# Two graph layers on eight cores: every column tile by fp32 matmuls with the adjacency stationary, row sums moved to VectorE, eighteen tile slots

### Which function is being tuned?

```python
def L0(x, adj, W1, b1, W2, b2):
    h = (x @ W1.T + b1) @ W2.T + b2
    A = adj + eye(4096)
    r = A.sum(axis=1) ** -0.5
    return (r[:, None] * A * r[None, :]) @ h
def L1(x, adj, W, b):
    d = adj.sum(axis=1) ** -0.5
    return relu((d[:, None] * adj * d[None, :]) @ x @ W + b)
h = maximum(layernorm(x), 0)
x = x + L0(h, adj, W1, b1, W2, b2)
h = maximum(layernorm(x), 0)
x = x + L1(h, adj, W, b)
```

### What was edited?

All 28 column tiles other than those of group 7 are now "col": before, 10 were, and 18 were "colT". The steps "colT", "s", "sfold", "sred", "uh", "ul", "hi", "lo" and "psum" are gone, and accT, sacc and UH with them. Of the row sums of the tiles with c >= r, 32 are made by VectorE (17 before), 4 by TensorE (7 before) and none by GpSimd (12 before). Three tiles of row 0 are loaded ahead of x, and the groups of x are spread among the tiles up to row 2. There are 18 tile slots in place of 12, five of them in space that the second layer's operands take over; 83 tile loads in place of 89. ScalarE makes the copy "turned". The order in which the second layer takes the groups is new.

```diff
-SLOTS = 12
+SLOTS, MORE_SLOTS = 13, 5
 X_SLOTS = GROUPS // 2
 HI_RING = 4
 X_RING, Y_RING = 3, 3
-END_ORDER = (2, 5, 4, 6, 3, 1, 7, 0)
+END_ORDER = (0, 2, 3, 4, 6, 1, 5, 7)
 END_OF = {g: i for i, g in enumerate(END_ORDER)}
...
 PE_ORDER = """
-ones 0 4, ones 0 5, turn 0, ones 0 7, hidden 0, turn 1, deg 0, turn 2, ones 1 2, ones 1 3, hidden 1, row 1 0
-turn 3, ones 1 5, hidden 2, hidden 3, turn 4, colT 0 0, hidden 4, row 2 0, turn 5, deg 1, hidden 5, turn 6
-col 1 1, hidden 6, col 0 1, turn 7, row 2 1, hidden 7, deg 2, row 3 0, row 3 1, col 2 2, row 3 2, ones 3 7
-colT 0 2, deg 3, col 1 2, row 4 0, row 4 1, colT 3 3, row 4 2, colT 0 3, row 4 3, row 5 0, colT 1 3, deg 4
-colT 2 3, row 5 1, col 4 4, row 5 2, col 0 4, row 5 3, row 5 4, colT 1 4, deg 5, colT 2 4, row 6 0, colT 3 4
-row 6 1, col 5 5, row 6 2, row 6 3, colT 0 5, row 6 4, colT 1 5, row 6 5, row 7 0, colT 2 5, deg 6, colT 3 5
-row 7 1, col 4 5, row 7 2, col 6 6, row 7 3, row 7 4, colT 0 6, row 7 5, colT 1 6, row 7 6, colT 2 6, deg 7
-colT 3 6, sfold 0, sfold 1, colT 4 6, sfold 2, col 5 6, sfold 3, sfold 4, late 2, late 5, turn0 2, late 4
...
+ones 0 4, turn 0, turn 1, ones 0 6, hidden 0, hidden 1, turn 2, deg 0, ones 1 2, turn 3, hidden 2, hidden 3
+row 1 0, turn 4, col 0 0, hidden 4, ones 1 6, turn 5, deg 1, hidden 5, row 2 0, turn 6, col 1 1, hidden 6
+col 0 1, row 2 1, turn 7, hidden 7, deg 2, row 3 0, col 2 2, row 3 1, col 1 2, row 3 2, col 0 2, deg 3
+row 4 0, row 4 1, col 3 3, row 4 2, col 2 3, row 4 3, col 1 3, deg 4, col 0 3, row 5 0, col 4 4, row 5 1
+col 3 4, row 5 2, col 2 4, row 5 3, col 1 4, row 5 4, col 0 4, deg 5, row 6 0, row 6 1, col 5 5, row 6 2
+col 4 5, row 6 3, col 3 5, row 6 4, col 2 5, row 7 0, col 1 5, row 6 5, col 0 5, deg 6, row 7 1, row 7 2
+col 6 6, row 7 3, col 5 6, row 7 4, col 4 6, row 7 5, col 3 6, row 7 6, col 2 6, deg 7, col 1 6, col 0 6
+late 0, late 2, turn0 0, late 3, proj 0, turn0 2, late 4, proj 2, turn0 3, late 6, proj 3, turn0 4, late 1
...
 DVE_ORDER = """
-sum 0 2, stats 0, stats 1, stats 2, fold 0, stats 3, ubias 0, degA 0, stats 4, d0 0, scaleU 0, d1 0, s 0 0
-ubias 1, stats 5, sum 1 6, stats 6, ubias 2, ubias 3, stats 7, fold 1, ubias 4, sum 2 2, degA 1, sum 2 4, d0 1
-ubias 5, scaleU 1, d1 1, add 1 1, ubias 6, sum 2 7, add 0 1, fold 2, sum 3 4, degA 2, ubias 7, d0 2, scaleU 2
-s 0 2, d1 2, sum 3 6, add 2 2, fold 3, sum 4 4, add 0 2, degA 3, d0 3, scaleU 3, s 3 3, d1 3, add 1 2, s 0 3
-sum 4 5, sum 4 6, sum 4 7, s 1 3, add 0 3, s 2 3, fold 4, sum 5 5, degA 4, d0 4, scaleU 4, d1 4, sum 5 6
...
+sum 0 0, sum 0 1, sum 0 2, stats 0, sum 0 3, stats 1, sum 0 5, stats 2, stats 3, sum 0 7, ubias 0, ubias 1
+fold 0, sum 1 1, degA 0, stats 4, d0 0, sum 1 3, scaleU 0, ubias 2, stats 5, ubias 3, sum 1 4, sum 1 5
+add 0 0, d1 0, ubias 4, sum 1 7, fold 1, sum 2 2, degA 1, stats 6, d0 1, ubias 5, stats 7, scaleU 1, sum 2 3
+sum 2 4, sum 2 5, ubias 6, d1 1, add 1 1, add 0 1, sum 2 6, sum 2 7, fold 2, sum 3 3, ubias 7, degA 2, d0 2
+scaleU 2, sum 3 4, d1 2, add 2 2, sum 3 5, sum 3 6, add 1 2, sum 3 7, fold 3, add 0 2, degA 3, sum 4 4, d0 3
...
 LOAD_ORDER = """
-t 0 0 0, t 0 1 1, t 0 2 2, t 0 3 3, t 0 4 4, t 0 5 5, x 0, weights, x 1, t 0 6 6, x 2, t 0 7 7, x 3, t 1 1 5
-t 1 2 4, x 4, t 1 3 7, t 1 0 8, t 1 4 6, t 1 5 9, x 5, t 1 6 7, x 6, t 1 7 8, t 2 2 6, x 7, t 2 0 10, t 2 3 7
-t 2 4 0, t 2 5 8, t 2 1 10, t 2 6 9, t 2 7 11, t 3 3 0, t 3 0 5, t 3 4 8, t 3 1 1, t 3 5 10, t 3 6 11, t 3 2 5
...
+t 0 0 13, t 0 1 12, t 0 2 11, x 0, weights, t 0 3 10, x 1, t 0 4 9, t 0 5 8, x 2, t 0 6 7, x 3, t 0 7 0
+t 1 1 14, t 1 2 6, x 4, t 1 3 5, t 1 0 4, x 5, t 1 4 15, t 1 5 3, t 1 6 2, t 1 7 1, t 2 2 16, x 6, t 2 0 13
+x 7, t 2 3 4, t 2 4 1, t 2 5 0, t 2 1 13, t 2 6 7, t 2 7 14, t 3 3 2, t 3 0 12, t 3 4 17, t 3 1 14, t 3 5 13
...
-            sacc = sb("sacc", [P, OWN, GN], F32, early)
-            UH = sb("UH", [P, 2, 2, QB, HID], F32R, early)
-            folded = sb("folded", [P, GN], F32, early)
+            tiles = [sb(f"tiles{k}", [P, QB, GN], F32, early) for k in range(SLOTS)]
+            more_tiles = [sb(f"more_tiles{k}", [P, QB, GN], F32, early) for k in range(MORE_SLOTS)]
+        low = [sb(f"low{k}", [P, QB, GN], F32R) for k in range(SLOTS)]
         Yparts = sb("Yparts", [P, Y_RING, 2, QB, DF], F32R)
-        with ExitStack() as early:
-            tiles = sb("tiles", [P, SLOTS, QB, GN], F32, early)
-        low = sb("low", [P, SLOTS, QB, GN], F32R)
         hi = sb("hi", [P, HI_RING, 2, GN], F32R)
         U = sb("U", [P, N // P, UW])
         acc = sb("acc", [P, N // P, UW])
-        accT = sb("accT", [P, OWN, GN])
...
+        def slot(k):
+            return tiles[k] if k < SLOTS else more_tiles[k - SLOTS]
...
+            def more_slots_used():
+
+                act.wait_ge(unit_ps, more_units)
+                act.wait_ge(sum_ok, more_sums)
...
```

More of the change, by code:

```diff
@@ L56 @@
-own 0
+ones 0 4, turn 0, turn 1, ones 0 6, hidden 0, hidden 1, turn 2, deg 0, ones 1 2, turn 3, hidden 2, hidden 3
[3 more added lines that the diff above has]
+col 3 4, row 5 2, col 2 4, row 5 3, col 1 4, row 5 4, col 0 4, deg 5, row 6 0, row 6 1, col 5 5, row 6 2
@@ L57 @@
+col 4 5, row 6 3, col 3 5, row 6 4, col 2 5, row 7 0, col 1 5, row 6 5, col 0 5, deg 6, row 7 1, row 7 2
+col 6 6, row 7 3, col 5 6, row 7 4, col 4 6, row 7 5, col 3 6, row 7 6, col 2 6, deg 7, col 1 6, col 0 6
+late 0, late 2, turn0 0, late 3, proj 0, turn0 2, late 4, proj 2, turn0 3, late 6, proj 3, turn0 4, late 1
+proj 4, turn0 6, late 5, turn0 1, proj 6, late 7, proj 1, turn0 5, own 0, proj 5, turn0 7, own 2, own 3
+proj 7, own 4, own 6, own 1, own 5, own 7
 """
 DVE_ORDER = """
-sum 0 2, stats 0, stats 1, stats 2, fold 0, stats 3, ubias 0, degA 0, stats 4, d0 0, scaleU 0, d1 0, s 0 0
@@ L60 @@
-ubias 1, stats 5, sum 1 6, stats 6, ubias 2, ubias 3, stats 7, fold 1, ubias 4, sum 2 2, degA 1, sum 2 4, d0 1
-ubias 5, scaleU 1, d1 1, add 1 1, ubias 6, sum 2 7, add 0 1, fold 2, sum 3 4, degA 2, ubias 7, d0 2, scaleU 2
-s 0 2, d1 2, sum 3 6, add 2 2, fold 3, sum 4 4, add 0 2, degA 3, d0 3, scaleU 3, s 3 3, d1 3, add 1 2, s 0 3
-sum 4 5, sum 4 6, sum 4 7, s 1 3, add 0 3, s 2 3, fold 4, sum 5 5, degA 4, d0 4, scaleU 4, d1 4, sum 5 6
-add 4 4, sum 5 7, s 1 4, add 0 4, fold 5, s 2 4, s 3 4, degA 5, add 1 4, add 2 4, sum 6 6, d0 5, scaleU 5
@@ L65 @@
[L65 to L69, removed]
@@ L70 @@
-olov 4 1, x1 3, stats2 3, lateadd 7, ylow 4, x1 1, turned 7, ylow 6, lateadd 0, stats2 1, ylow 3, x1 7
-turned 0, stats2 7, olov 3 1, ylow 1, olov 1 0, olov 1 1, x1 0, stats2 0, olov 7 1, ylow 7, ylow 0
+sum 0 0, sum 0 1, sum 0 2, stats 0, sum 0 3, stats 1, sum 0 5, stats 2, stats 3, sum 0 7, ubias 0, ubias 1
+fold 0, sum 1 1, degA 0, stats 4, d0 0, sum 1 3, scaleU 0, ubias 2, stats 5, ubias 3, sum 1 4, sum 1 5
+add 0 0, d1 0, ubias 4, sum 1 7, fold 1, sum 2 2, degA 1, stats 6, d0 1, ubias 5, stats 7, scaleU 1, sum 2 3
@@ new lines @@
+sum 2 4, sum 2 5, ubias 6, d1 1, add 1 1, add 0 1, sum 2 6, sum 2 7, fold 2, sum 3 3, ubias 7, degA 2, d0 2
+scaleU 2, sum 3 4, d1 2, add 2 2, sum 3 5, sum 3 6, add 1 2, sum 3 7, fold 3, add 0 2, degA 3, sum 4 4, d0 3
+scaleU 3, d1 3, sum 4 5, add 3 3, sum 4 6, add 2 3, sum 4 7, fold 4, sum 5 5, add 1 3, degA 4, d0 4, add 0 3
+scaleU 4, d1 4, sum 5 6, add 4 4, sum 5 7, fold 5, add 3 4, add 2 4, sum 6 6, add 1 4, sum 6 7, degA 5, fold 6
+add 0 4, d0 5, scaleU 5, d1 5, add 5 5, sum 7 7, add 4 5, add 3 5, add 2 5, add 1 5, add 0 5, degA 6, fold 7
@@ L72 @@
+d0 6, scaleU 6, d1 6, add 6 6, add 5 6, add 4 6, add 3 6, add 2 6, degA 7, d0 7, scaleU 7, add 1 6, d1 7
+add 0 6, lateadd 0, olov 2 1, lateadd 2, lateadd 3, x1 0, stats2 0, lateadd 4, x1 2, stats2 2, lateadd 6, x1 3
+stats2 3, lateadd 1, ylow 0, x1 4, stats2 4, x1 6, lateadd 5, ylow 2, lateadd 7, stats2 6, x1 1, ylow 3
+olov 3 0, ylow 4, stats2 1, x1 5, stats2 5, ylow 6, olov 4 1, olov 6 0, x1 7, olov 6 1, olov 1 0, stats2 7
+ylow 1, olov 5 0, ylow 5, olov 5 1, olov 7 0, ylow 7
 """
 ACT_ORDER = """
-relu0 0, turned0 0, relu0 1, relu0 2, turned0 1, acc 0, turned0 2, relu0 3, hi 0 0 0, uh 0, hi 0 0 1, relu0 4
@@ L75 @@
[L75 to L83, removed]
+relu0 0, relu0 1, turned0 0, turned0 1, relu0 2, relu0 3, turned0 2, acc 0, turned0 3, relu0 4, relu0 5
+turned0 4, turned0 5, acc 1, relu0 6, turned0 6, relu0 7, turned0 7, acc 2, acc 3, acc 4, acc 5, acc 6, acc 7
@@ L84 @@
+ohi 0 0, ohi 0 1, ohi 2 0, ohi 2 1, b2a 0, turned 0, b2a 2, turned 2, b2a 3, turned 3, b2a 4, relu 0, turned 4
+yhi 0, relu 2, yhi 2, turned 6, b2a 6, relu 3, turned 1, yhi 3, b2a 1, relu 4, turned 5, b2a 5, ohi 3 0, yhi 4
+relu 6, turned 7, ohi 3 1, ohi 4 0, b2a 7, yhi 6, ohi 4 1, ohi 6 0, ohi 6 1, ohi 1 0, relu 1, ohi 1 1, yhi 1
+relu 5, ohi 5 0, yhi 5, ohi 5 1, relu 7, ohi 7 0, yhi 7, ohi 7 1
 """
 POOL_ORDER = """
-psum 0 0, psum 0 1, psum 0 3, norm 0, psum 0 6, norm 1, norm 2, psum 1 1, norm 3, pow0 0, pow1 0, norm 4
@@ L87 @@
[L87 to L95, removed]
```

(152 more changed lines are left out.)

31 lines of the change are left out of this document (2 added, 29 removed).

### Where does the old version spend its time?

One profiled execution on the slowest core, in us unless ns is written; L12 is line 12 of the kernel. 1 busy time (PEld: TensorE's weight loads), 2 busy tenths in 40 slices (PEclk: granted clock), 3 DMA queues, 4 the chain that ended last, 5 costly groups with the idle time before them and its releaser, 6 DMA issues.

```text
span 432.3 us, 7388 instructions; the slowest of 8 cores (422.2 to 432.3 us)
## 1 busy us (share of the span) xinstructions
PE 363.5 (84%) x2492; PEld 334.1 (77%) x2492; DVE 292.5 (68%) x444; ACT 127.9 (30%) x193; POOL 258.3 (60%) x162
## 2 busy tenths in 40 slices
...
GB/s 212 327 251 355 305 294 318 319 339 309 319 318 346 342 282 262 95 326 329 312 215 315 345 294 218 352 320 313 343 139 176 229 78 85 55 81 14 1 0 49
DMA packets 16596, 103.55 MB, mean 240 GB/s; under 512 B 1840, under 2 KB 2992, under 8 KB 5168
## 3 DMA queue, kind: packets, MB, share of 16 engines
...
## 4 chain that ended last, share of the span: by engine, by line
PE 34%; DVE 26%; DMA 19%; issue 10%; POOL 4%; SPq 3%; ACT 2%; DVEq 1%; POOLq 0%; ACTq 0%
PE ps L787 18%; DMA tiles<-adj 17%; DVE sacc L578 13%; POOL low L462 3%; PE ps L921 2%; PE ps L876 2%; DMA tiles<-x 2%; PE ps L877 2%; PE ps L878 2%; PE ps L832 2%; DVE rsum L529 2%; SPq L386 1%; PE ps L937 1%; DVE stats L497 1%; PE ps L939 1%
## 5 line engine op out<-in xcount | busy, mean ns | idle before, releaser
L787 PE MATMUL ps<-U,tiles 128*128 128x130 f32 (+1 forms) x1472 | 173.5, 279 | 3.6 <-DVE U L564 1.5
L787 PEld LDWEIGHTS ps<-U,tiles 128*128 128x128 f32 x1472 | 171.7, 195 | 5.3 <-issue 4.3
L462 POOL TENSOR_TENSOR low<-tiles,hi 128x1024 fp32r<-128x1024 f32 x36 | 97.8, 2734 | 73.3 <-DVE sacc L578 73.3
L578 DVE SCALAR_TENSOR_TENSOR sacc<-tiles,U,sacc 128x512 f32<-128x512 f32 x67 | 90.5, 1354 | 14.1 <-DMA tiles<-adj 7.6
L724 ACT ACTIVATE hi<-tiles 128x1024 fp32r<-128x1024 f32 x36 | 36.8, 1052 | 72.1 <-DMA tiles<-adj 54.1
L876 PE MATMUL ps<-hi,UH 128*128 128x512 f32 x72 | 34.0, 473 | 26.0 <-POOL low L462 18.5
L787 PE MATMUL ps<-pick_one,tiles 128*128 128x2 f32 (+1 forms) x224 | 32.2, 292 | 24.6 <-DMA tiles<-adj 24.6
L787 PEld LDWEIGHTS ps<-pick_one,tiles 128*128 128x128 f32 x224 | 32.1, 233 | 24.9 <-issue 24.9
L876 PEld LDWEIGHTS ps<-hi,UH 128*128 128x128 f32 x72 | 15.2, 211 | 34.1 <-issue 31.9
L877 PE MATMUL ps<-hi,UH 128*128 128x512 f32 x72 | 31.0, 431 | 0.0
L878 PE MATMUL ps<-low,UH 128*128 128x512 f32 x72 | 30.7, 427 | 0.0
...
## 6 DMA issues: line engine op xcount, KB each, us to landing
...
```

What stands on the lines that cost most here:

```text
L462: nc.gpsimd.tensor_tensor(low_half, tile, hi[:, high_of(r, c, half)[0]].bitcast(F32), ALU.subtract).then_inc(lo_ok, 1)
L578: last = nc.vector.scalar_tensor_tensor(out=sacc[:, r], in0=tile[:, b], scalar=d0_of(c, b), in1=sacc[:, r], op0=ALU.mult, op1=ALU.add)
L787: last = nc.tensor.matmul(ps[:, bank, b * UW + cols.start:b * UW + cols.stop], tile[:, j, at:at + P], operand(j), start=opens and b == 0 a ...
```

### How fast was the old version?

| what | value |
|---|---|
| time, median of 3 runs | 435.02 us (434.25 to 436.18) |
| the profiled execution: its time, its span | 433.87 us, 432.3 us |
| busy PE, DVE, ACT, POOL | 363.5, 292.5, 127.9, 258.3 us |
| granted TensorE clock, by core | 0.936 to 0.947 of full speed |
| tile loads from HBM | 89 of 1 MB |

### Did it help?

Run time went down by 7.9%.

The changed kernel took 400.69 us (median of 4 runs, 399.75 to 401.48) against 434.63 us for the kernel before (4 runs): a ratio of 0.9213 with a 95% interval of 0.918 to 0.9245. It is 34 us faster; 414 us was forecast.

A forecast was written before the change was run, and what follows sets the result against it. VectorE was taken to set the pace up to 330 us; afterwards only TensorE's idle time could shrink. The profile's 432.3 - 8 - 12 gave 412 us, 414 with the median 2.7 us above that span; range 398 to 438.

The forecast's parts named there:

- the mechanism that the forecast named: Up to 330 us, VectorE's weighted column sums (90.5 us) release GpSimd's subtractions, which release TensorE's turned columns.
- U 8 us sooner: Start: the first scaled U, at 54.7 us before, comes 8 us earlier with the hidden layer done before the last tile lands.
- 12 back of 34 us idle: From 40 to 320 us: of TensorE's 34 us of idle time, 12 us come back.
- the loads and the degree chain: Rows 1 to 4: these keep pacing the work, so the rest of the 34 us idle beyond the 12 stays.
- TensorE's work stays near 363 us: Whole kernel: with its folds gone TensorE's work stays near 363 us, so only its idle time can shrink.
- 18 dearer tiles: TensorE: a tile with stationary fp32 takes 3.5 us, a turned one 3.2; eighteen tiles add 5 us.
- three fewer row sums: TensorE: three fewer row sums at 3.5 us take 10 us away, mostly in the idle start.
- The last 102 us keep their work: After 330.31 us: the stretch, 102 us long, keeps its work.
- The way to the other side: TensorE before 330 us: mean clock falls from 0.92 to 0.83, adding 29 us, 444 us in all; slower given 0.14.
- VectorE's passes: VectorE's row sums: two passes each without GpSimd's long passes beside them, 2.5 us per sum; VectorE gets lighter.
- The 15 further sums: VectorE: 15 added row sums cost 15 x 2.5 = 37 us, against 90.5 us of weighted sums removed.

### Why was the prediction right, and where its steps missed?

The forecast was 414 us (398 to 438), faster at 0.78; measured were 400.69 us against 434.63, a ratio of 0.9213. Direction and range held; the gain of 34 us was well above the 20.6 us forecast. The forecast was the span before less 8 us at the start and less 12 us of TensorE's idle time in the middle. The middle is the stage from the first to the last scaling of U, the hidden layer scaled by the degrees. On the slowest cores the start gave nothing, the idle time in the middle 20.5 us, TensorE's busy time there 7.7 us and the last stage 4.6 us; for the last two the sum had no term. That the 8 us too many hid a part of what was missing is luck.

- **Main cause.** The gain comes from taking away the turned columns (the column tiles that TensorE multiplied in high and low parts), and within them from VectorE's weighted sums. In the kernel before, GpSimd had to wait for these sums before it could make a low part (73.3 us in all), TensorE for GpSimd (18.5 us) and for one late addition (7.3 us). This is the mechanism that the forecast named. With the plain columns alone, and loads, slots and row sums as before, the kernel took 409.85 us against 437.55 on the same chip, that is 27.7 us less. With 49 of the 67 passes of line 578, the weighted sums, left out and all else of the kernel before kept, it took 413.25 us in one run, that is 24 us less.
- **"U 8 us sooner" at the start: missed.** The first scaling of U was at 54.7 us and is at 54.9 (in the mean of the eight cores 52.9 and 52.0). VectorE after (start, us, what, and in brackets the idle time before it):

```profile
47.54 0.23 DVE L532 TENSOR_SCALAR degree<-ps 128x4 f32<-128x4 f32 x2
49.66 1.40 DVE L480 BATCH_NORM_STATS2 stats<-more_tiles 128x6 f32<-128x256 f32 x4 [1.89 <-DMA more_tiles<-x]
...
52.39 1.23 DVE L512 TENSOR_TENSOR rsum<-rsum,tiles 128x1024 f32<-128x1024 f32 x1
53.72 1.23 DVE L513 TENSOR_TENSOR rsum<-rsum,tiles 128x1024 f32<-128x1024 f32 x1
54.86 0.69 DVE L547 TENSOR_TENSOR U<-U 128x512 f32<-128x512 f32 x1
```

The degree of row group 0 was there at 47.5 us and GpSimd's root of it at 48.9, but VectorE's order puts the statistics of a group of x, for which it waits 1.89 us, and a row sum of row 1 ahead of the scaling. VectorE has 29.2 us of work up to it in place of 18.2.

- **"12 back of 34 us idle": the term that was mis-sized.** TensorE's idle time in the middle stage fell from 34.0 to 13.5 us, so 20.5 us came back. I kept too much of it for the loads and the degree chain. With plain columns alone, 7.6 us were left, at the same loads.
- **"TensorE's work stays near 363 us": 12 us too high.** It is 350.7 us. The forecast's own terms (18 dearer tiles 5 us more, three fewer row sums 10 us less, the folds, 2.9 us, gone) come to 355.6 and not to 363. The row sums on TensorE went from 32.2 to 17.3 us, 14.9 us less and not 10. The clock does not stay either: up to the first scaled U it was 0.81 and is 0.97, in the middle stage 0.94 and 0.96, over the cores 0.936 to 0.947 before and 0.969 to 0.978 after. How much of the rest is the clock is not shown.
- **"The last 102 us keep their work": nearly.** From the last scaling of U to the end it was 110.1 us and is 105.5; in the mean of the eight cores 108.6 and 105.8. With the plain columns alone the mean was 108.1, so most of this belongs to the rest of the change: one tile fewer left after the last degree and the new order of the second layer. How they divide was not tried.
- **The way to the other side, denser fp32 work and so a lower clock, did not occur.** For two stretches of 40 us TensorE was busy all the time, and the granted clock was 1.00, the upper of its two levels (2.4 GHz). The rows give the stretch, its length, the busy time of TensorE, of its weight loads, of VectorE, ScalarE and GpSimd, then the clock, the DMA share and GB/s:

```profile
160.00:200.00 40.00, 40.00 (x360) 40.00 (x359) 14.46 (x24) 0.18 (x1) 2.47 (x4) 1.00 0.99 339
240.00:280.00 40.00, 40.00 (x360) 40.00 (x359) 6.11 (x16) 0.60 (x1) 3.67 (x3) 1.00 0.81 280
```

The other seven cores show the same in both. In the middle stage the clock was 0.94 with 34.0 us idle (before), 0.96 with 13.5 (after) and 0.99 with 7.6 (the plain columns alone). The Trainium skill, "TensorE: Matmul & The Clock Gate", "What's actually happening", has the gate set by how busy the array has been, with 2.4 GHz for a busy array and 1.2 GHz for an idle one. The trace agrees in direction.

- **VectorE's passes: right in length, but not what they add up to.** Row-sum passes were forecast at about 1.2 us each without GpSimd beside them, and took 1.225 us in the median and 1.227 at most on line 512, where before the worst took 3.2 us. The 15 further sums were to add 37 us; VectorE's row sums went from 47.2 us (26 passes) to 70.4 us (56 passes), so 23 us more, because the passes that were there before got shorter too. In all VectorE lost 95 us of work, more than the 90.5 less 37 that was forecast.

The remaining 6 us or so between the plain columns alone (ratio 0.9359) and the whole change (0.9213) come from row sums, loads, slots and order together. In the mean of the cores they are mostly in the middle stage (243.9 to 237.2 us), where TensorE is busy 11.8 us less and idle 5.1 us more. Neither half gave this alone. The new row sums on the old loads took 420.5 us, 10.7 more than the old sums on them: there TensorE waits 13.1 us for VectorE's biases. The old row sums on the new loads took 421.57 us: there TensorE's idle time in the middle stage is that of after, and its busy time is 16.6 us longer. Which of the slots, x's place or the order matters most stays open.
